# Moving norms, copies and transposes to other places in the attention step of a transformer block

## The chip, the cores and the metric

The kernel runs on one core of one Trainium2 chip. The metric is the device time of one launch in microseconds. Before the change it is 1027.97 us, the median of three runs (1027.09 to 1028.59).

## The reference

The block has an attention with relative positions and a feed-forward part with a router; 16 sequences of 512 tokens, 128 features.

```python
def reference(x, W_q, ..., rel_k_table, rel_v_table, router_w, router_bias, sw1, sw3, sw2, ew1, ew2):
    # attention: 16 heads of 8 features, causal
    scores = einsum('bhqd,bhkd->bhqk', Qh, Kh)
    scores = (scores + einsum('bhqd,qkd->bhqk', Qh, rel_k)) / sqrt(8)     # rel_k: distance clipped to -2..2
    attn = softmax(where(causal, scores, -1e9))
    out = einsum('bhqk,bhkd->bhqd', attn, Vh) + einsum('bhqk,qkd->bhqd', attn, rel_v)
    attention = out @ W_o + b_o
    # feed-forward: a shared expert and 2 of 8 routed experts
    shared = silu(xf @ sw1) * (xf @ sw3) @ sw2
    s = sigmoid(xf @ router_w.T)            # top 2 of s + router_bias; gates are the two s, normalised
    routed = sum over experts of gate * (gelu(xf @ ew1[e]) @ ew2[e])
    # the block
    x = x + layernorm(attention(layernorm(x)))
    x = x + layernorm(shared + routed of layernorm(x))
```

## The kernel before

The kernel has two parts, one after the other. The attention part runs 19 steps (t0 = 0 to 18; every engine runs its own list through `steps`). In a step four stages work on four different sequences: F (sequence t0: first norm, queries, keys), A (t0 - 1: the row maxima of the scores), B (t0 - 2: the exponentials and the products with the values) and C (t0 - 3: the last products, the output projection, the second and third norm, the router's logits). Steps 3 to 15 hold all four stages. Steps 0 to 2 lack the later ones, 16 has no F, 17 has B and C, 18 has C alone. Each engine follows its list in written order; engines wait for each other by semaphores (`S[...]`).

TensorE runs 20 rounds per step (`step(st)` in its part). Round r makes two score units of stage A (`s_unit`, `s_part`, `s_masks`: s(2r), s(2r+1), scores for the maxima) and two of stage B (`e_unit`, `e_part`: e(2r), e(2r+1), scores for the exponentials). After the rounds with r mod 5 = 1, 2 and 4 it adds products with the values (`av_part`, groups of four heads). Ahead of a round stand the other uses of PSUM that the dictionary `AT` puts there: `xT` (transposes of the first norm), `q`, `k`, `v0`, `e_sums`, `s_tok`, `m0` and `m1` (transposes of half the maxima), `av0` to `av3`, `oT`, `oproj`, `xn2`, `logits`.

Score units go through rings of three PSUM banks: s(i) takes the bank that the maximum of s(i-3) frees, e(i) the one that the exponential of e(i-3) frees; `v0` and `oproj` take turns in the first ring, `xT`, `oT`, `q` and `k` in the second. The smaller results share one bank (`misc`), in the order e_sums, av2, m1, av3, s_tok, av0, m0, av1, xn2, logits; each use waits until the one before has been copied out.

VectorE takes the 40 maxima of a step (`s_max`, called by `maxima(lo, hi)`). Between them stand: `ln1_bn` and `aggregate(st1)`, the statistics of the first norm; `max_half`, which turns half of the maxima into what the exponentials subtract (m16) and into differences (d01); `values_out`; `s_tok_out`; `y_out`, `y_bn` and `aggregate(st2)`, the second norm's statistics; `x1_bn` and `aggregate(st3)`, the third's; and `av_tok_out`, which for odd groups also writes `o_tok`. In steps 17 and 18 parts of the router's gates follow (`gates_scores`, `gates_second`, `gates_shares`).

ScalarE takes the 40 exponentials (`exps(lo, hi)`) and between them copies results out of PSUM: `s_rows_out`, `mT_out` (m0, m1), `av_out`, `v_out`, `xT_out`, `oT_out`, `q_out`, `k_out`, `kd_out`, `xn2T_out`, `logits_out`, and `p_near_exp`, an exponential of d01.

GpSimd zeroes what lies beyond the diagonal in the exponentials (`mask_tiles`, 20 masks per step, `masks(lo, hi)`) and does the norms: `normalise` waits for the statistics that `aggregate` announces and then runs four operations (L621 var, L622 subtract, L624 power, L626 multiply). It also does `split` (the low halves of q and k), `near_products` and `near_half`.

SP issues the loads that lay out q and k for the next step (`stacks_out`, after `split`), the rows of maxima (`maxima_out`, after `mT_out`) and the shifted values.

Of the kernel before, what the change touches and what calls it, by code (L numbers as in the profile page):

```python
# [16 lines left out]
NSEQ, SEQ = 16, 512  # L17
# [27 lines left out]
AT = {"e_sums": 1, "av2": 2, "m1": 4, "v0": 5, "av3": 6, "xT": 6, "s_tok": 7, "oT": 7, "q": 9,  # L45
      "k": 10, "oproj": 11, "av0": 14, "m0": 15, "av1": 17, "xn2": 18, "logits": 19}
# [6 lines left out]
def ring_order(uses, units):  # L53

    return [what for _, what in sorted([(2 * AT[w] - 0.5, w) for w in uses] + [(i, f"{units}{i}") for i in range(NUNIT)])]

# [96 lines left out]
EARLY = NSEQ - 2  # L153
HIDDEN = 5
LAG = 5
FIRST = 5
# [67 lines left out]
def block_kernel(nc, x, W_q, b_q, W_k, b_k, W_v, b_v, W_o, b_o, rel_k, rel_v,  # L224
                 router_w, router_bias, sw1, sw3, sw2, ew1, ew2, out):
    ctx = ExitStack()
    with ctx:  # L227
# [69 lines left out]
        s_tok = sb("s_tok", [P, 2, NT, H])  # L297
# [19 lines left out]
        oT = sb("oT", [P, SEQ])  # L317
# [10 lines left out]
        xn2 = y  # L328
# [234 lines left out]
        def _(pool):  # L563
# [115 lines left out]
            def step(st):  # L679
                own.begin(st)  # L680

                def masks(lo, hi):
                    if st.B:
                        mask_tiles(st, lo, hi)

                if st.B:
                    near_half(st, st.b, 1)
                masks(0, 3)
                if st.F:
                    normalise(st, st.f, xn[:, :, :], tiles(xr[:, st.seq(st.f), :]), mv1, var1, rs1,  # L690
                              "stats1").then_inc(S["xn_ready"], 1)
                masks(3, 10)
                if st.F:
                    split(st)
                if st.t0 == 0:
                    masked_columns()
                masks(10, 12)
                if st.C:
                    own.mark(normalise(st, st.c, y[:, :, :], y[:, :, :], mv2, var2, rs2, "stats2"))
                    own.settle()  # L700
                    xv = xr[:, st.seq(st.c), :]
                    pool.tensor_tensor(xv, xv, y[:, :, :].rearrange("p i d -> p (i d)"),
                                       ALU.add).then_inc(S["x1_ready"], 1)
                if st.t0 == 1:
                    selectors()
                masks(12, 15)
                if st.t0 == NSEQ + 2:
                    low_half(Ffn(0), 0)
                if st.C:
                    normalise(st, st.c, xn2[:, :, :], tiles(xr[:, st.c, :]), mv3, var3, rs3,  # L710
                              "stats3").then_inc(S["xn2_ready"], 1)
                masks(15, 16)
                if st.F:
                    near_products(st)
                masks(16, 20)
                if st.A:
                    near_half(st, st.a, 0)
# [45 lines left out]
        def _(act):  # L763
# [103 lines left out]
            def xn2T_out(st):  # L867

                act.wait_ge(S["misc_full"], st.misc("xn2") + 1)
                act.copy(xn2T[:, :], ps_misc[:, :]).then_inc(S["misc_free"], 1)  # L870
# [42 lines left out]
            def step(st):  # L913
                def exps(lo, hi):

                    if st.B:
                        for i in range(lo, hi):
                            exp_unit(st, i)
# [6 lines left out]
                exps(2, 3)  # L925
                if st.B:
                    p_near_exp(st, st.b, 1)
                exps(3, 7)
                if st.B:
                    mT_out(st, st.b, 1)  # L930
                exps(7, 9)
# [18 lines left out]
                exps(20, 24)  # L950
                if st.F:
                    kd_out(st, 0)
                exps(24, 25)
                exps(25, 30)
                if st.F:
                    kd_out(st, 1)
                exps(30, 31)
                if st.B:
                    av_out(st, st.b, 1)
                exps(31, 32)  # L960
                if st.A:
                    mT_out(st, st.a, 0)
                exps(32, 35)
                if st.A:
                    p_near_exp(st, st.a, 0)
                if st.t0 == NSEQ + 2:
                    ffn_part(Ffn(0), 0, FIRST)
                if st.C:
                    xn2T_out(st)
                exps(35, 37)  # L970
                if st.C:
                    logits_out(st)
                exps(37, 39)
                if st.B:
                    av_out(st, st.b, 2)
                exps(39, 40)
# [47 lines left out]
        def _(dve):  # L1024
# [72 lines left out]
            def ln1_bn(st):  # L1097

                dve.wait_ge(x_loaded[min(st.t0, 2)], 16)
                need(dve, S["xn_ready"], st.at(st.f, 1))  # L1100
                bn(xr[:, st.seq(st.f), :], st1)
# [181 lines left out]
            def step(st):  # L1283
                own.begin(st)

                def maxima(lo, hi):
                    if st.A:
                        for i in range(lo, hi):
                            s_max(st, i)

                if st.F:
                    ln1_bn(st)
# [6 lines left out]
                if st.t0 == NSEQ + 1:  # L1299

                    dve.wait_ge(S["misc_free"], Step(NSEQ).misc("logits") + 1)
                    gates_scores(0, EARLY)
                maxima(3, 7)
                if st.F:
                    aggregate(st1, mv1, "stats1")
                maxima(7, 9)
                maxima(9, 10)
                if st.A:
                    values_out(st)
                maxima(10, 11)  # L1310
                if st.t0 == NSEQ + 2:
                    split_weights()
# [7 lines left out]
                maxima(11, 13)  # L1320
                if st.t0 == NSEQ + 1:
                    gates_second(0, EARLY)
                maxima(13, 18)
                if st.A:
                    s_tok_out(st)
                maxima(18, 22)
# [6 lines left out]
                maxima(23, 24)  # L1333
                if st.A:
                    max_half(st, st.a, 0)
                maxima(24, 25)
                if st.t0 == NSEQ + 1:
                    gates_shares(0, EARLY)
                maxima(25, 28)
                if st.B:  # L1340
                    av_tok_out(st, st.b, 0)
                maxima(28, 30)
# [4 lines left out]
                maxima(30, 32)  # L1347
                if st.C:
                    aggregate(st3, mv3, "stats3")
                maxima(32, 36)  # L1350
                if st.B:
                    av_tok_out(st, st.b, 1)
                maxima(36, 40)
# [477 lines left out]
```

## Time and profile before

| | us |
|---|---|
| median of three runs (1027.09 to 1028.59) | 1027.97 |
| profiled execution | 1024.06 |
| its span, first to last instruction | 1022.3 |
| TensorE busy in the span | 886.1 (87%) |
| VectorE busy | 840.7 (82%) |
| GpSimd busy | 728.1 (71%) |
| ScalarE busy | 672.2 (66%) |

The profile counts the time in which an engine has an instruction of its own at work; waiting is not counted. Shares over the whole span mix the attention part with the feed-forward part. How long one step of the attention is, and which engine waits for which in it, is read from the order of the instructions in time.

### The profile page before, as it was taken

The numbers are of one execution on the slowest core, as the hardware profiler recorded it, in microseconds if no ns is written. First come the engines' busy times: TensorE is split into PE (matmuls) and PEld (weight loads), VectorE is DVE, ScalarE is ACT, GpSimd is POOL, SyncE is SP. The second block draws the span as 40 slices with busy tenths as digits, with TensorE's granted clock in tenths as the row PEclk, the third lists the DMA queues.
The fourth block names the chain that finished last, engine by engine and source line by source line (L and its number), as shares of the span: only waits on it lengthen the run. The fifth ranks groups of instructions, "written<-read, shape, count | busy, mean of one in ns | idle before, by whom it ended". The sixth has DMA issues, their size and how long they took to land. (4 is left out here: it accounts for less than half of the span.)

```text
span 1022.3 us, 23461 instructions
## 1 busy us (share of the span) xinstructions
PE 886.1 (87%) x7655; PEld 515.8 (50%) x7655; DVE 840.7 (82%) x1948; ACT 672.2 (66%) x1305; POOL 728.1 (71%) x940
## 2 busy tenths in 40 slices
PE   2778889889889899898988988987668999999995
PEld 0324444444444444444444444432257888787784
DVE  5578888888988888888888898888558888888884
ACT  2038677777676776767777767666256767767674
POOL 4135686866867768678686686665367898998987
PEclk9959999999999999999999999999879999999998
DMA  2710110111101101011010110102314555546541
GB/s 49 172 44 33 36 45 32 48 34 41 47 32 45 42 33 51 29 44 45 31 48 33 42 48 30 45 20 57 122 63 135 178 158 176 163 146 181 158 165 31
DMA packets 64004, 74.93 MB, mean 73 GB/s; under 512 B 10032, under 2 KB 39600, under 8 KB 63904
## 3 DMA queue, kind: packets, MB, share of 16 engines
q1 hardware_dynamic: 61536, 73.17, 22.5%
q8 instruction: 56, 0.92, 0.4%
q10 hardware_dynamic: 2368, 0.48, 0.3%
q14 instruction: 44, 0.36, 0.1%
HBM read 43.75 MB, written 8.65 MB: 51 GB/s over the span
## 5 line engine op out<-in xcount | busy, mean ns | idle before, releaser
L1129 DVE TENSOR_REDUCE mx<-ps_s 128x1 f32<-128x512 f32 (+2 forms) x640 | 409.4, 682 | 82.8 <-PE ps_s L1541 82.3
L800 ACT ACTIVATE prob<-ps_e 128x512 f32<-128x512 f32 x640 | 349.5, 606 | 101.6 <-PE ps_e L1498 101.4
L642 POOL TENSOR_SCALAR_AFFINE_SELECT prob<-prob 128x516 f32<-128x516 f32 (+1 forms) x320 | 174.8, 571 | 139.6 <-ACT prob L800 139.6
L1520 PE MATMUL ps_s<-ks,qs 63*128 63x512 f16 (+3 forms) x1024 | 224.7, 312 | 47.0 <-DVE mx L1129 31.9
L1498 PE MATMUL ps_e<-qs,ks 64*128 64x512 f16 (+3 forms) x1024 | 210.6, 304 | 3.7 <-ACT prob L800 1.7
L722 POOL TENSOR_TENSOR hidden_low<-hidden,hidden_high 128x512 fp32r<-128x512 f32 x144 | 189.8, 1341 | 22.3 <-ACT hidden_high L990 21.0
L1558 PE MATMUL ps_av<-prob,vp 128*32 128x512 f32 (+3 forms) x2048 | 181.5, 450 | 4.3 <-POOL prob L642 4.2
L1520 PEld LDWEIGHTS ps_s<-ks,qs 63*128 63x128 f16 x1024 | 67.2, 95 | 183.6 <-DVE mx L1129 82.1
L990 ACT CAST hidden_high<-hidden 128x512 fp32r<-128x512 f32 x160 | 98.5, 615 | 60.5 <-DVE hidden L1438 27.0
L1541 PE MATMUL ps_s<-masked_at,below_r 64*128 64x128 bf16 (+3 forms) x640 | 103.6, 211 | 0.0
L1541 PE MATMUL ps_s<-masked_at,below 64*128 64x130 bf16 (+3 forms) x640 | 91.8, 213 | 0.0
L1498 PEld LDWEIGHTS ps_e<-qs,ks 64*128 64x128 f16 x1024 | 67.9, 94 | 29.9 <-ACT prob L800 18.5
L1442 DVE TENSOR_TENSOR hidden<-gate_rows,ps_e 128x512 f32<-128x512 f32 x96 | 62.9, 680 | 13.7 <-ACT ps_e L1006 13.4
L1558 PEld LDWEIGHTS ps_av<-prob,vp 128*32 128x32 f32 x2048 | 47.3, 109 | 52.5 <-issue 27.3
L1541 PEld LDWEIGHTS ps_s<-masked_at,below_r 64*128 64x128 bf16 x640 | 59.9, 97 | 18.3 <-issue 2.0
L1006 ACT ACTIVATE ps_e<-ps_e 128x512 f32<-128x512 f32 x96 | 55.8, 581 | 8.0 <-PE ps_e L1675 8.0
L1541 PEld LDWEIGHTS ps_s<-masked_at,below 64*128 64x128 bf16 x640 | 53.1, 97 | 13.4 <-issue 2.2
L672 POOL TENSOR_TENSOR v_near<-v_near,p 128x256 f32<-128x256 f32 x64 | 39.1, 632 | 18.8 <-ACT p L892 12.4
L624 POOL TENSOR_TENSOR rs<-var,neg_half 128x4 f32<-128x4 f32 x48 | 48.9, 1020 | 3.8
L621 POOL TENSOR_SCALAR var<-mv 128x4 f32<-128x4 f32 x48 | 10.1, 210 | 53.2 <-DVE mv L1092 50.9
L1566 PEld LDWEIGHTS ps_misc<-ident,av_s 128*128 128x128 f32 x256 | 27.7, 144 | 32.5 <-issue 29.3
L1566 PE MATMUL ps_misc<-ident,av_s 128*128 128x128 f32 x256 | 43.1, 292 | 1.0 <-ACT av_s L865 1.0
(188 smaller groups left out, 1857.2 us busy)
## 6 DMA issues: line engine op xcount, KB each, us to landing
gate_rows<-gates_dram SPq DMA_DIRECT2D x128, 256.0 KB, 3.6
qs<-qh SPq DMA_DIRECT2D x128, 32.0 KB
qs<-ql SPq DMA_DIRECT2D x128, 32.0 KB
xnT_dram<-oT SPq DMA_DIRECT2D x16, 256.0 KB, 2.0
xeT<-xnT_dram SPq DMA_DIRECT2D x16, 256.0 KB, 2.7
out<-result SPq DMA_DIRECT2D x16, 256.0 KB, 2.3
v_near<-v_back SPq DMA_DIRECT2D x16, 254.0 KB
ks<-kh SPq DMA_DIRECT2D x124, 32.0 KB
```

The costliest lines, as they stand in the source:

```text
L642: pool.affine_select(out=v, in_=v, compare_op=ALU.is_ge, fill=0.0, base=-2, pattern=cols, channel_multiplier=-1).then_inc(S["p_masked"], 1)
L722: pool.tensor_tensor(hidden_low[hid(f, i)][:, :].bitcast(F32R), hidden[hid(f, i)][:, :], hidden_high[hid(f, i)][:, :], ALU.subtract).then_ ...
L800: act.activation(prob[g % 2][:, u, b, :], ps_e[bank][:, :], ACT.Exp, scale=SCALE).then_inc(S["e_done"], 1)
L990: act.copy(hidden_high[hid(f, i)][:, :].bitcast(F32R), hidden[hid(f, i)][:, :]).then_inc(S["high_ready"], 1)
L1006: act.activation(front[k % 4][:, :], front[k % 4][:, :], ACT.Gelu).then_inc(S["act_ready"], 1)
L1129: dve.tensor_reduce(out, src, AX.X, ALU.max).then_inc(s_free[bank], 1)
L1442: dve.tensor_tensor(hidden[hid(f, i)][:, :], gate_rows[:, k, :], front[k % 4][:, :], ALU.mult).then_inc(S["hidden_ready"], 1)
L1498: last = pe.matmul(scores[:, at:at + WIDTH[kt]], ks[par][rows, pr, P * kt:P * kt + P], qs[par][rows, pr, P * kt:SEQ], start=True, stop=True)
L1520: pe.matmul(scores[:, at:at + P * (qt + 1)], qs[par][rows, 2 * g + off, P * qt:P * qt + P], ks[par][rows, 2 * g + off, 0:P * (qt + 1)], st ...
L1541: last = pe.matmul(diagonals(both[b], u, part), (below if b == part else below_r)[rows, :], columns, start=False, stop=(part == 1))
L1558: last = pe.matmul(ps_av[32 * j:32 * j + 32, P * kt:SEQ], vp[par][:, kt, 4 * g + j, :], prob[g % 2][:, u, j % 2, at:at + w], start=(kt == ...
L1566: last = pe.transpose(dst(i), src(i), unit)
```

## The change

The change moves places in the four hand-written lists and in `AT`. On TensorE `s_tok` goes from round 7 to 10, `av0` from 14 to 11 and `m0` from 15 to 16. On GpSimd the first norm moves ahead by one mask, the second by two, the third by one. On ScalarE `p_near_exp` and `mT_out` of stage B move ahead by one exponential, `kd_out` 0 ahead by two, `kd_out` 1 and `mT_out` of stage A behind by two, `xn2T_out` ahead of the other `p_near_exp`, `logits_out` behind by two, and the last `av_out` behind the last exponential. On VectorE `ln1_bn` goes from the head of the step to behind maximum 5, `s_tok_out` behind maximum 18, `max_half` of stage A behind maximum 24 with `av_tok_out` 0 after it, `aggregate(st3)` ahead by one maximum, `av_tok_out` 1 by two, and `gates_second` (step 17 alone) ahead of `av_tok_out` 3. The feed-forward loop is the same in both kernels. Cut to what is moved:

```diff
-AT = {"e_sums": 1, "av2": 2, "m1": 4, "v0": 5, "av3": 6, "xT": 6, "s_tok": 7, "oT": 7, "q": 9,
-      "k": 10, "oproj": 11, "av0": 14, "m0": 15, "av1": 17, "xn2": 18, "logits": 19}
+AT = {"e_sums": 1, "av2": 2, "m1": 4, "v0": 5, "av3": 6, "xT": 6, "oT": 7, "q": 9, "s_tok": 10, "k": 10,
+      "oproj": 11, "av0": 11, "m0": 16, "av1": 17, "xn2": 18, "logits": 19}
...
-                masks(0, 3)
+                masks(0, 2)
                 if st.F:
                     normalise(st, st.f, xn[:, :, :], tiles(xr[:, st.seq(st.f), :]), mv1, var1, rs1,
                               "stats1").then_inc(S["xn_ready"], 1)
-                masks(3, 10)
+                masks(2, 10)
                 if st.F:
                     split(st)
...
-                masks(10, 12)
                 if st.C:
                     own.mark(normalise(st, st.c, y[:, :, :], y[:, :, :], mv2, var2, rs2, "stats2"))
...
-                masks(12, 15)
+                masks(10, 14)
                 if st.t0 == NSEQ + 2:
                     low_half(Ffn(0), 0)
                 if st.C:
                     normalise(st, st.c, xn2[:, :, :], tiles(xr[:, st.c, :]), mv3, var3, rs3,
                               "stats3").then_inc(S["xn2_ready"], 1)
-                masks(15, 16)
+                masks(14, 16)
...
                 exps(0, 2)
                 if st.A:
                     s_rows_out(st)
-                exps(2, 3)
                 if st.B:
                     p_near_exp(st, st.b, 1)
-                exps(3, 7)
+                exps(2, 6)
                 if st.B:
                     mT_out(st, st.b, 1)
-                exps(7, 9)
+                exps(6, 9)
...
-                exps(20, 24)
+                exps(20, 22)
                 if st.F:
                     kd_out(st, 0)
-                exps(24, 25)
-                exps(25, 30)
+                exps(22, 32)
                 if st.F:
                     kd_out(st, 1)
-                exps(30, 31)
                 if st.B:
                     av_out(st, st.b, 1)
-                exps(31, 32)
+                exps(32, 33)
+                if st.t0 == NSEQ + 2:
+                    ffn_part(Ffn(0), 0, FIRST)
+                exps(33, 34)
                 if st.A:
                     mT_out(st, st.a, 0)
-                exps(32, 35)
+                exps(34, 35)
+                if st.C:
+                    xn2T_out(st)
+                exps(35, 36)
                 if st.A:
                     p_near_exp(st, st.a, 0)
-                if st.t0 == NSEQ + 2:
-                    ffn_part(Ffn(0), 0, FIRST)
-                if st.C:
-                    xn2T_out(st)
-                exps(35, 37)
+                exps(36, 39)
                 if st.C:
                     logits_out(st)
-                exps(37, 39)
+                exps(39, 40)
                 if st.B:
                     av_out(st, st.b, 2)
-                exps(39, 40)
...
-                if st.F:
-                    ln1_bn(st)
                 maxima(0, 2)
...
-                maxima(3, 7)
+                maxima(3, 6)
+                if st.F:
+                    ln1_bn(st)
+                maxima(6, 7)
                 if st.F:
                     aggregate(st1, mv1, "stats1")
...
                 maxima(10, 11)
+                if st.t0 == NSEQ + 1:
+                    gates_second(0, EARLY)
+                maxima(11, 12)
                 if st.t0 == NSEQ + 2:
                     split_weights()
                 if st.C:
                     av_tok_out(st, st.c, 3)
...
-                maxima(11, 13)
-                if st.t0 == NSEQ + 1:
-                    gates_second(0, EARLY)
-                maxima(13, 18)
+                maxima(12, 19)
                 if st.A:
                     s_tok_out(st)
-                maxima(18, 22)
+                maxima(19, 22)
...
-                maxima(23, 24)
+                maxima(23, 25)
                 if st.A:
                     max_half(st, st.a, 0)
-                maxima(24, 25)
                 if st.t0 == NSEQ + 1:
                     gates_shares(0, EARLY)
-                maxima(25, 28)
                 if st.B:
                     av_tok_out(st, st.b, 0)
-                maxima(28, 30)
+                maxima(25, 30)
...
-                maxima(30, 32)
+                maxima(30, 31)
                 if st.C:
                     aggregate(st3, mv3, "stats3")
-                maxima(32, 36)
+                maxima(31, 34)
                 if st.B:
                     av_tok_out(st, st.b, 1)
-                maxima(36, 40)
+                maxima(34, 40)
```

## Rows read from the trace of the kernel before

**Rows 1.** VectorE in order of time: start us, length us, instruction, count, [idle before].
```profile
274.95 1.27 DVE L1129 TENSOR_REDUCE mx<-ps_s 128x1 f32<-128x512 f32 x2
...
277.70 0.68 DVE L1129 TENSOR_REDUCE mx<-ps_s 128x4 f32<-128x512 f32 x1
...
315.61 0.86 DVE L1087 BATCH_NORM_STATS2 st<-xr 128x6 f32<-128x128 f32 x4
316.38 1.27 DVE L1129 TENSOR_REDUCE mx<-ps_s 128x1 f32<-128x512 f32 x2
...
606.72 1.27 DVE L1129 TENSOR_REDUCE mx<-ps_s 128x1 f32<-128x512 f32 x2
```
**Rows 2.** Busy time in five stretches of one step's length, their sum and mean.
```profile
sum 207.10, PE 186.80 PEld 93.74 DVE 180.29 ACT 150.29 POOL 153.24; mean PE 37.36 PEld 18.75 DVE 36.06 ACT 30.06 POOL 30.65
```
**Rows 3.** TensorE in order of time, round 2 of the step.
```profile
278.44 0.28 PE L1520 MATMUL ps_s<-ks,qs 63*128 63x256 f16 x1 [0.23 <-DVE mx L1129]
```
**Rows 4.** Order of time, VectorE, ScalarE, TensorE: head of the same step.
```profile
280.79 0.69 DVE L1129 TENSOR_REDUCE mx<-ps_s 128x1 f32<-128x512 f32 x1 [0.34 <-PE ps_s L1541]
...
285.48 0.68 DVE L1129 TENSOR_REDUCE mx<-ps_s 128x1 f32<-128x512 f32 x1
...
277.81 0.26 ACT L892 ACTIVATE p<-d 128x64 f32<-128x64 f32 x1 [1.44 <-DVE d L1158]
...
280.52 0.60 ACT L800 ACTIVATE prob<-ps_e 128x512 f32<-128x512 f32 x1 [0.99 <-PE ps_e L1498]
281.11 0.58 ACT L885 COPY mT<-ps_misc 8x512 f16<-8x512 f16 x1
...
280.69 0.39 PE L1566 MATMUL ps_misc<-ident,m 128*8 128x128 f16 x4
```
**Rows 5.** Order of time, VectorE, GpSimd, TensorE: the first norm of that step.
```profile
281.40 0.37 DVE L1092 BATCH_NORM_AGGREGATE mv<-st 128x2 f32<-128x6 f32 x4
...
281.98 0.19 POOL L621 TENSOR_SCALAR var<-mv 128x4 f32<-128x4 f32 x1
...
285.46 1.01 POOL L642 TENSOR_SCALAR_AFFINE_SELECT prob<-prob 128x516 f32<-128x516 f32 x2
...
285.65 0.63 PE L1566 MATMUL ps_e<-ident,xn 128*128 128x128 f32 x4 [0.91 <-ACT prob L800]
```
**Rows 6.** Order of time, TensorE: the transposes s_tok, the keys.
```profile
287.87 0.46 PE L1566 MATMUL ps_misc<-ident,s_rows 64*128 64x64 f32 x4
...
293.81 1.12 PE L1586 MATMUL ps_e<-xnT,wk 128*128 128x512 f32 x2 [0.34 <-ACT qf L823]
```
**Rows 7.** Order of time, VectorE, GpSimd, ScalarE, TensorE: the tail of that step.
```profile
307.09 0.38 DVE L1092 BATCH_NORM_AGGREGATE mv<-st 128x2 f32<-128x6 f32 x4
...
307.66 0.20 POOL L621 TENSOR_SCALAR var<-mv 128x4 f32<-128x4 f32 x1 [1.24 <-DVE mv L1092]
...
306.40 0.56 ACT L885 COPY mT<-ps_misc 8x512 f16<-8x512 f16 x1
...
308.07 0.66 PE L1566 MATMUL ps_misc<-ident,av_s 128*128 128x128 f32 x4
...
311.35 0.63 PE L1566 MATMUL ps_misc<-ident,y 128*128 128x128 f32 x4 [0.75 <-POOL y L626]
```
**Rows 8.** One line's instructions: duration in ns, shortest, median, longest; first and last start.
```profile
L1158 DVE SCALAR_TENSOR_TENSOR d<-m,s_tok x64: 177/194/1077, 55.0 to 687.6; 128x32 f32<-128x32 f16 x64
```
**Rows 9.** VectorE in order of time, first maxima of step 2.
```profile
71.26 1.29 DVE L1129 TENSOR_REDUCE mx<-ps_s 128x1 f32<-128x512 f32 x2 [2.67 <-PE ps_s L1541]
```
**Rows 10.** Order of time, VectorE and TensorE, step 17.
```profile
700.16 0.62 DVE L1260 SCALAR_TENSOR_TENSOR sel<-one,sel 128x448 f32<-128x448 f32 x1
...
704.32 0.62 DVE L1263 TENSOR_TENSOR one<-one 128x448 f32<-128x448 f32 x1
...
707.70 0.69 DVE L1197 TENSOR_TENSOR y<-ps_s,bo 128x512 f32<-128x512 f32 x1 [2.76 <-PE ps_s L1606]
...
700.38 0.93 PE L1566 MATMUL ps_e<-ident,o_tok 128*128 128x128 f32 x4 [2.92 <-DVE o_tok L1189]
```

More of the change, by code:

```diff
@@ L1302, in step @@
                     gates_scores(0, EARLY)
-                maxima(3, 7)
+                maxima(3, 6)
+                if st.F:
+                    ln1_bn(st)
+                maxima(6, 7)
                 if st.F:
                     aggregate(st1, mv1, "stats1")
-                maxima(7, 9)
-                maxima(9, 10)
+                maxima(7, 10)
                 if st.A:
```

## The prediction, made before the changed kernel was run

> **What bounds the kernel now.** I read four views: the busy time by stretches, the instructions of each engine in order of time over one step, the same for the last steps, and single lines with their shortest and longest durations. The attention part runs 19 steps; the thirteen of them with t0 = 3 to 15 hold all four stages and are alike: the first maximum of a step starts at 274.95, the next step's at 316.38, one seven steps on at 606.72 [rows 1]. A step is 41.43 us. In it TensorE is busy 37.36, VectorE 36.06, GpSimd 30.65 and ScalarE 30.06 us [rows 2]. No engine is full: VectorE and TensorE wait for each other by turns, and only an instruction on that alternating chain is worth its time.
>
> The hand-over sets the walk below. Maxima follow each other by 0.59 to 0.60 (two take 1.27, one 0.68). The score bank that a maximum frees lets TensorE's half round start 0.74 after the maximum started (277.70 to 278.44) [rows 1, 3]. So VectorE work that stands ahead of a maximum can stop TensorE, and TensorE's extra work (transposes, projections) stops VectorE one round later. The feed-forward loop is not touched by the diff; I carry it over unchanged.
>
> **The change, part by part.** No instruction is added or dropped; places change. I walk one full step with t = 0 at its first maximum and name the gain by which a point comes earlier than before, counted from the step's start.
>
> Head, VectorE. ln1_bn leaves the place ahead of maximum 0: 0.77 gained (315.61 to 316.38) [rows 1]. It comes back ahead of maximum 6, where VectorE now waits 0.34 for TensorE [rows 4]. The half maximum runs from 1.2 to 2.76 (276.15 to 277.70 before), maxima 2 to 5 and av_tok_out end at 5.44, ln1_bn at 6.23; round 3 is done at 6.01, so maximum 6 starts at 6.23, 0.39 later than its old 5.84. Gain after it: about 0.4.
>
> Head, ScalarE. p_near_exp moves one exponential ahead, mT_out too. ScalarE runs in written order, so what stands behind a copy whose input is not ready waits. p_near_exp starts 2.86 after maximum 0 (277.81), because the half maximum ends then; ScalarE already waits 1.44 [rows 4]. Now exponential 2 is behind it and starts at 3.03; TensorE's e5 needs its bank and can go at 3.03 + 0.65 = 3.68, where VectorE's maximum 2 (2.76 + 0.74) allows 3.50: 0.17. mT_out started 0.42 after the m transposes (280.69 to 281.11), and exponential 6 ran before it, at 280.52 [rows 4]. Now exponential 6 is behind it. The transposes follow round 3, at 5.93; the copy starts at 6.35, exponential 6 at 6.81, e9 at 7.46. Maximum 6 would allow 6.23 + 0.74 = 6.97. So 0.49 is lost, and it passes on to the values of round 5 and to their copies: maximum 10 starts at 11.40, against 10.53 (285.48) + 0.77 before [rows 4]. Gain: about -0.1. The head pays back all that it won.
>
> First norm. GpSimd starts it one mask earlier in its order, but 0.58 after the statistics (281.40 to 281.98) [rows 5] it was already only just free: it is the statistics that set it, and they keep their place behind maximum 6. The move ahead is worth nothing by itself. The x transposes follow 3.67 after its start, at 11.07, and TensorE waits less (0.91 before [rows 5]) only because it comes later; round 6 ends at 12.66, gain 0.1. Masks 2 and 3 (two took 1.01 [rows 5]) now run behind the norm and end 0.6 before TensorE's first value product of that group needs them. That slack is their cover; without it they would cost at most one mask.
>
> s_tok. Its four transposes (0.46 from first to last, about 0.4 of issue) leave round 7 [rows 6] and stand ahead of k in round 10, where TensorE waited 0.34 for ScalarE's qf [rows 6]. There they cost 0.05. s_tok_out goes behind maximum 18 and waits 0.2. Gain from round 7 on: 0.5. av0 moves from round 14 to 11, where TensorE runs ahead of y_out anyway: free. Maximum 24 moves ahead of the half maximum; VectorE's sum is the same and TensorE's wait goes from round 13 to round 14 (1.6 there). Gain at maximum 28: 0.37.
>
> Second and third norm. Masks 10 and 11 no longer stand ahead of the second norm; by the walk it is then set by its statistics and starts 0.9 earlier, but x1_bn did not wait for it. The third norm is the one that pays: it waited 1.24 for stats3, and TensorE waited 0.75 for it [rows 7]. The statistics go one maximum (0.60) earlier, which with the gain so far makes 0.95: 31.98 on VectorE, 32.55 on GpSimd (0.57 later, 307.09 to 307.66), xn2 transposed at 36.25. Masks 10 to 13 end 0.6 before they are needed.
> Against this stands mT_out(a, 0), now behind exponential 33, with kd_out(1), av_out(b, 1) and two exponentials ahead: it ran 1.7 before av1 needed the bank (306.40 and 308.07) [rows 7], and now ends at 33.73, where TensorE would be at 33.56: 0.2, inside the time to xn2. Round 18 ends at 37.49, maximum 38 starts at 39.31, the next step at 40.54. The step becomes 40.54: 0.89 less.
>
> SP's queue loses nothing: kl is ready 0.5 earlier, and the stack loads, mT rows and xnT rows behind it keep their order. kd_out(1) and logits_out later, and av_out(b, 2) behind the last exponential: each still ends 0.8 or more before its reader, no cost; beyond that, its delay in full.
>
> Bounds of the step. Below: the two ScalarE holds cost nothing, 40.54 - 0.66 = 39.9. Above: nothing is won, 41.4. I take 40.54, since the hand-over rule fits the rows to 0.01.
> VectorE's two small steps of the half maximum are a further unknown: d took 0.18 to 1.08 us, median 0.19 [rows 8]; they already meet GpSimd's work twice in a step, and I keep today's lengths.
>
> Thirteen steps: 13 x 0.89 = 11.6 gained.
> Step t0 = 16 has no first norm: there is no ln1_bn to take from its head (0.6 of the thirteenth gain falls away), and both ScalarE holds stay (0.6 with its lighter rounds). Loss 1.2, between 0.3 and 1.6.
> Start: in steps 1 and 2 ln1_bn lay in a wait (2.67 before the second's maximum 0 [rows 9]); now it delays the norm by 0.77 less the 0.4 of s_tok, on the way to the next loads. Loss 0.5, between 0 and 1.5.
> Step t0 = 17 has no maxima, so what stands between them follows directly. gates_second now precedes av_tok_out(c, 3). It takes 700.16 to 704.94, 4.78 [rows 10]. Queued behind it are that call's four operations, the last of them o_tok, for which TensorE already waits 2.92 at the o transposes; TensorE is in order, so all rounds from 7 on wait, and y, which VectorE awaits 2.76 at 707.70 [rows 10], comes later by as much. No cover is left. Masks 10 and 11 behind the second norm add at most 1.01, less 0.7 by which that norm starts sooner. Loss 5.1, between 3 (if slack later in the step takes some) and 5.8.
>
> Sum: -11.6 + 1.2 + 0.5 + 5.1 = -4.8 us. The profiled execution took 1024.06 (span 1022.3), which makes 1019.3; it lies 0.4% under the median of the runs, 1027.97, so for that: 1023.
>
> **The rivals.**
> 1. Forecast: step about 40.5, the t0 = 17 loss in full: 1023, own range 1018 to 1027.
> 2. The holds on ScalarE are covered (exponential 6 and 2 not needed in time by TensorE): step 39.9. 13 x 0.66 = 8.6 and about 0.6 more in step 16: 1014. For it: ScalarE waits 0.99 ahead of exponential 6 today [rows 4], so it is not short of time. Against: e9 cannot have a bank before.
> 3. The wait only moves: the tail's 0.5 is eaten at av1, step 40.9: 1028.
> 4. Slower: ScalarE's in-order holds grow. The place is mT_out(b, 1), p_near_exp(b, 1) and mT_out(a, 0). If they hold the exponentials 0.9 more per step than walked, the step is 41.4 and only the losses stay: 1028 + 6.8 = 1035. It decides from 0.4 more per step on (then 1028). For it: the three copies now have almost no slack. Against: VectorE keeps 5 us of waits per step that can take some.
> 5. VectorE's small operations collide more with GpSimd's moved norms. If each half maximum meets one more full wait of the kind that made d 1.08, less what it meets now, about 0.65 a step: 1023 + 8.5 = 1032.
> Of the rule behind this, the Trainium skill (SBUF — State Buffer, Who interferes with whom) says that an instruction of VectorE with two SBUF inputs and one of GpSimd that reads SBUF exclude each other for a whole instruction; by that rule the spread of d is waiting, and the outcome is rival 5.
> The trace agrees in so far as d spreads from 0.18 to 1.08 [rows 8]; that the collisions grow is not shown.
> 6. The change doesn't do what it says: the norms don't start sooner, since each waits for its statistics. For the first norm I hold this true; for the third it would leave the step at 41.0: 1029.
>
> **How the numbers follow.** Chances: 1 (1023) 0.45; 2 (1014) 0.17; 3 and 6 (1028, 1029) 0.17; 4 (1035) 0.15; 5 (1032) 0.06. A measurement here can tell 0.2%, about 2 us, from no change: faster is under 1025.9, slower over 1030.0. Of case 1, four fifths lie under 1025.9 (0.36), with case 2: 0.53, and a share of 3 and 6: 0.55. Slower: 4 and 5 and a little of 6: 0.24. Same: 0.21. The range leaves out the ends of cases 2 and 4: 1014 to 1034.
>
> **What would show it.** Right: maximum 0 to maximum 0 about 40.5 in t0 = 3 to 15; ScalarE idle ahead of mT_out(b, 1) and TensorE's e9 waiting for ScalarE; var of the first norm still 0.58 behind its statistics; no wait of 0.75 ahead of xn2; s_tok inside the wait for qf; o transposes of t0 = 17 waiting about 7.7. Wrong: the step at 41 or more with av1 or e9 waiting long, or under 40 with e9 on time; or an o wait in t0 = 17 that is made up before the step's end.

## The result and the profile after

| | before | after |
|---|---|---|
| median of the timed runs, us | 1027.53 (1026.19 to 1028.59) | 1017.00 (1015.60 to 1019.57) |
| ratio, 95% interval | | 0.9905 (0.9889 to 0.9921) |
| profiled execution, us | 1024.06 | 1017.21 |
| its span | 1022.3 | 1015.5 |
| TensorE, VectorE, GpSimd, ScalarE busy | 886.1, 840.7, 728.1, 672.2 | 877.0, 830.3, 727.5, 674.1 |

The change makes the kernel faster by 10.5 us, where 4.8 was forecast (1023; the range 1014 to 1034 holds 1017). The two profiled executions differ by 6.8 only.

By the places in time, from the start of a step's first maximum to the next one's, the 6.8 is made of: start +0.5 (forecast +0.5); the 13 full steps 14.5 less (forecast 11.0 up to this point, 11.6 less the 0.6 that falls away at step 16's head); step 16 +0.5 (forecast 0.6); step 17, last maximum to last exponential, +6.5 (40.6 to 47.1, forecast 5.1). What follows is the same to 0.1.

Busy time of the kernel after, one full step, columns as in [rows 2]; the number ahead of the last two is the granted clock of TensorE:

```profile
310.99:351.30 40.31, 36.50 (x411) 18.39 (x412) 35.29 (x91) 30.25 (x62) 30.57 (x46) 1.00 0.12 41
```

The step is 40.31 (41.43 in [rows 1]). VectorE is busy 0.77 less [rows 2] although it runs the same instructions. VectorE of the kernel after in order of time, y of two steps, then the half maximum of stage A and o_tok of the tail:

```profile
333.39 0.68 DVE L1194 TENSOR_TENSOR y<-ps_s,bo 128x512 f32<-128x512 f32 x1
...
337.14 0.27 DVE L1151 SCALAR_TENSOR_TENSOR m<-mx,s_best 128x32 f16<-128x32 f32 x1
337.44 0.29 DVE L1155 SCALAR_TENSOR_TENSOR d<-m,s_tok 128x32 f32<-128x32 f16 x2
...
345.58 0.42 DVE L1186 TENSOR_TENSOR o_tok<-num,rden 128x256 f32<-128x256 f32 x1
...
373.69 0.68 DVE L1194 TENSOR_TENSOR y<-ps_s,bo 128x512 f32<-128x512 f32 x1
```

The two d take 0.29 here; the longest of [rows 8] were of this place. GpSimd beside it: m (to 337.41) ends just behind the subtract of the second norm (to 337.36), d starts behind both, and the power that follows does not hold d up.

```profile
336.32 1.04 POOL L622 TENSOR_TENSOR y<-y,mv 128x512 f32<-128x512 f32 x1
337.44 1.07 POOL L624 TENSOR_TENSOR rs<-var,neg_half 128x4 f32<-128x4 f32 x1
```

TensorE and ScalarE of the kernel after, head and tail of that step:

```profile
317.49 0.57 ACT L884 COPY mT<-ps_misc 8x512 f16<-8x512 f16 x1 [1.27 <-PE ps_misc L1560]
...
318.61 0.33 PE L1492 MATMUL ps_e<-qs,ks 64*128 64x384 f16 x1 [0.83 <-ACT prob L799]
322.19 0.63 PE L1560 MATMUL ps_e<-ident,xn 128*128 128x128 f32 x4 [0.43 <-ACT prob L799]
347.05 0.63 PE L1560 MATMUL ps_misc<-ident,y 128*128 128x128 f32 x4 [0.29 <-POOL y L626]
```

The hold that the prediction named is there: ScalarE idles 1.27 ahead of mT_out(b, 1), and e9 waits 0.83 for the exponential behind it. The wait ahead of xn2 is 0.29 instead of 0.75 [rows 7]. Step 17 of the kernel after, TensorE and VectorE, and the busy time of the stretch from the one to the other:

```profile
691.80 1.08 PE L1560 MATMUL ps_e<-ident,o_tok 128*128 128x128 f32 x4 [7.37 <-DVE o_tok L1186]
...
700.71 0.69 DVE L1194 TENSOR_TENSOR y<-ps_s,bo 128x512 f32<-128x512 f32 x1 [9.06 <-PE ps_s L1600]
...
691.80:700.71 8.91, 8.65 (x50) 4.22 (x51) 0.00 (x0) 5.16 (x10) 1.69 (x3) 0.50 0.01 2
```

The o transposes wait 7.37 (forecast 7.7; 2.92 in [rows 10]). From their start to y 8.91 us go by; before it was 7.32 [rows 10]. The granted clock of this stretch is 0.50 (0.77 before): TensorE, after it had stood idle for 7.4 us, ran at 1.2 GHz all through it.

### The profile page after: what moved, and what is told of

Its sections match the earlier page's. It is cut to its first block and busy times, and to the rows that moved or that the text cites. A ratio compares the mean times of both kernels' runs of the same rounds, so it can differ in the third digit from the quotient of the medians.

```text
span 1015.5 us, 23461 instructions
## 1 busy us (share of the span) xinstructions
PE 877.0 (86%) x7655; PEld 513.7 (51%) x7655; DVE 830.3 (82%) x1948; ACT 674.1 (66%) x1305; POOL 727.5 (72%) x940
## 5 line engine op out<-in xcount | busy, mean ns | idle before, releaser
L1514 PE MATMUL ps_s<-ks,qs 63*128 63x512 f16 (+3 forms) x1024 | 223.5, 311 | 40.5 <-DVE mx L1126 28.8
L1492 PE MATMUL ps_e<-qs,ks 64*128 64x512 f16 (+3 forms) x1024 | 206.1, 305 | 19.7 <-ACT prob L799 18.5
L1535 PE MATMUL ps_s<-masked_at,below_r 64*128 64x128 bf16 (+3 forms) x640 | 101.2, 211 | 0.0
L621 POOL TENSOR_SCALAR var<-mv 128x4 f32<-128x4 f32 x48 | 10.2, 214 | 66.0 <-DVE mv L1089 64.7
L672 POOL TENSOR_TENSOR v_near<-v_near,p 128x256 f32<-128x256 f32 x64 | 39.0, 631 | 19.3 <-ACT p L891 12.9
L1560 PE MATMUL ps_misc<-ident,av_s 128*128 128x128 f32 x256 | 42.4, 290 | 1.2 <-ACT av_s L864 1.0
```

The source lines that it names most:

```text
L1492: last = pe.matmul(scores[:, at:at + WIDTH[kt]], ks[par][rows, pr, P * kt:P * kt + P], qs[par][rows, pr, P * kt:SEQ], start=True, stop=True)
L1514: pe.matmul(scores[:, at:at + P * (qt + 1)], qs[par][rows, 2 * g + off, P * qt:P * qt + P], ks[par][rows, 2 * g + off, 0:P * (qt + 1)], st ...
L1535: last = pe.matmul(diagonals(both[b], u, part), (below if b == part else below_r)[rows, :], columns, start=False, stop=(part == 1))
L1560: last = pe.transpose(dst(i), src(i), unit)
```

## The experiments

My theory after the two traces had three parts: (1) the in-order copies of ScalarE cost what the prediction walked; (2) the small steps m, d and o_tok wait for GpSimd's wide operations, and the new places miss them; (3) the order in step 17 costs 5 to 6.5. Rivals: the holds are covered further on; the lengths are none of the place's doing; step 17 makes up its loss. "Step" is the time from a first maximum to the next in steps with the clock at 1.00; "step 17" is last maximum to last exponential; both from the profile. "Less" and "more" are of medians: against 1017.00 for versions of the kernel after, against the kernel before run beside them (1026.86) for its versions.

| kernel | median us | ratio to before | 95% | step | step 17 |
|---|---|---|---|---|---|
| before, again | 1025.85 | 0.9987 | 0.9972 to 1.0002 | 41.42 | 41.6 |
| after, again | 1015.65 | 0.9901 | 0.9877 to 0.9925 | 40.32 | 44.4 |
| after, gates_second back | 1011.60 | 0.9852 | 0.9831 to 0.9872 | 40.31 | 40.4 |
| after, ScalarE's head back | 1008.49 | 0.9839 | 0.9817 to 0.9862 | 39.85 | 44.7 |
| after, mT_out alone back | 1010.04 | 0.9831 | 0.9806 to 0.9856 | 39.85 | 45.4 |
| after, max_half back | 1024.49 | 0.9976 | 0.9963 to 0.9988 | 40.50 | 44.8 |
| after, ln1_bn back | 1017.67 | 0.9912 | 0.9890 to 0.9934 | 40.43 | 47.1 |
| before with s_tok | 1020.69 | 0.9931 | 0.9911 to 0.9951 | 41.03 | 40.7 |
| before with GpSimd's list | 1024.28 | 0.9973 | 0.9964 to 0.9982 | 41.22 | 39.8 |
| before with stats3 | 1021.13 | 0.9940 | 0.9925 to 0.9954 | 41.15 | 40.7 |
| after, both of the first two undone | 1004.75 | 0.9788 | 0.9772 to 0.9804 | 39.83 | 40.3 |
| the same, gates later | 1001.68 | 0.9757 | 0.9735 to 0.9779 | 39.84 | 37.1 |

**Step 17.**

```diff
-                maxima(10, 11)
-                if st.t0 == NSEQ + 1:
-                    gates_second(0, EARLY)
-                maxima(11, 12)
+                maxima(10, 12)
...
+                if st.t0 == NSEQ + 1:
+                    gates_second(0, EARLY)
                 maxima(12, 19)
```

> The changed kernel with gates_second back behind av_tok_out(c, 3), nothing else. Theory (the order of step 17 costs all that it lost): last o_tok of t0 = 17 comes 4.8 us earlier after the last maximum (14.0 instead of 18.8), TensorE waits about 2.9 instead of 7.4 ahead of the o transposes, and the 1.6 that the transposes and the projection behind that wait took longer goes too: 6.4 less, about 1010.6. Rival 1: the 1.6 has another cause and stays: 4.8 less, about 1012.2. Rival 2: the gates end later in return and the step's end hangs on them: no difference, 1017.

Measured: 5.4 less. TensorE and VectorE of this kernel in step 17:

```profile
686.34 1.08 PE L1559 MATMUL ps_e<-ident,o_tok 128*128 128x128 f32 x4 [2.68 <-DVE o_tok L1186]
...
693.64 0.69 DVE L1194 TENSOR_TENSOR y<-ps_s,bo 128x512 f32<-128x512 f32 x1 [2.60 <-PE ps_s L1599]
```

The wait is back at 2.7 and the stretch to y at 7.30. Rival 2 falls. The time lies between theory and rival 1, and a second execution of the kernel after says why: its step 17 took 44.4, the first one's 47.1. Its o transposes and y:

```profile
689.97 1.08 PE L1560 MATMUL ps_e<-ident,o_tok 128*128 128x128 f32 x4 [6.49 <-DVE o_tok L1186]
...
697.60 0.69 DVE L1194 TENSOR_TENSOR y<-ps_s,bo 128x512 f32<-128x512 f32 x1 [7.78 <-PE ps_s L1600]
```

The stretch to y takes 7.63 there, at a clock of 0.67. Up to the gates, that execution and the version with the order back run alike, both at 1.00 (the first execution at 0.67 and 1.3 later). Counted from the last maximum, the o transposes start at 17.83 and 13.13: the order alone costs 4.70 at that place and 4.0 at the end of the step. What the first execution lost beyond that, 2.7, came with the clock.

**ScalarE's head.**

```diff
+                exps(2, 3)
                 if st.B:
                     p_near_exp(st, st.b, 1)
-                exps(2, 6)
+                exps(3, 7)
                 if st.B:
                     mT_out(st, st.b, 1)
-                exps(6, 9)
+                exps(7, 9)
```

> The changed kernel with ScalarE's head of the step as before: p_near_exp(b, 1) behind exponential 2 and mT_out(b, 1) behind exponential 6, nothing else. Theory of the prediction (the two copies hold exponentials on the path, 0.17 + 0.49 per step): the wait of 0.83 ahead of e9 falls to about 0.3, the step becomes 39.65 to 39.8, 13 steps give 6.6 to 8.6 less: 1008 to 1011. Rival (what the head loses is waited for later in the step by TensorE anyway, at rounds 14 and 16): e9 comes earlier, but the step stays within 0.15 of 40.31: 1015 to 1019.

Measured: 8.5 less by the medians, 6.8 by the ratios; the step is 39.85, 0.46 shorter than 40.31. Thirteen steps make 6.0 and step 16 gives 0.9; in the profile another 2.4 lies in step 17, as much as two executions of the kernel after differ there. e9 no longer waits; TensorE's next waits in this kernel, and ScalarE ahead of exponential 6:

```profile
314.29 0.60 ACT L799 ACTIVATE prob<-ps_e 128x512 f32<-128x512 f32 x1 [0.99 <-PE ps_e L1493]
...
319.75 0.63 PE L1561 MATMUL ps_e<-ident,xn 128*128 128x128 f32 x4 [0.90 <-POOL xn L626]
```

The holds were real. Of the 0.66 walked, 0.2 was not to be had, because the x transposes then wait 0.90 for the first norm. To split the two copies, mT_out alone went back:

```diff
-                exps(2, 6)
+                exps(2, 7)
                 if st.B:
                     mT_out(st, st.b, 1)
-                exps(6, 9)
+                exps(7, 9)
```

> The changed kernel with mT_out(b, 1) alone back behind exponential 6, p_near_exp(b, 1) left ahead of exponential 2. The prediction's walk puts 0.49 of the two holds on mT_out and 0.17 on p_near_exp, and the second is in front of the first: what p_near_exp holds at e5 is passed on or hidden until e9. If the two add: step 40.31 less 0.3 to 0.4 = 39.9 to 40.0, 1011 to 1013. If only the later one counts: step 39.85, 1008. If p_near_exp is the larger: step over 40.1, 1014 to 1017.

Measured: 7.0 less, step 39.85. With the later hold gone the earlier one costs nothing; TensorE's e5 still waits 0.27 for ScalarE, and then no longer for ScalarE in the whole step, but 0.89 for the first norm:

```profile
313.31 0.28 PE L1492 MATMUL ps_e<-qs,ks 64*128 64x256 f16 x1 [0.27 <-ACT prob L799]
...
320.69 0.63 PE L1560 MATMUL ps_e<-ident,xn 128*128 128x128 f32 x4 [0.89 <-POOL xn L626]
```

**The half maximum.**

```diff
-                maxima(23, 25)
+                maxima(23, 24)
                 if st.A:
                     max_half(st, st.a, 0)
+                maxima(24, 25)
```

> The changed kernel with max_half(a, 0) back between maxima 23 and 24, nothing else. Theory (the two small steps m and d wait for GpSimd's subtract of the second norm when they fall into it): m or d of this half takes 0.7 to 0.9 us longer than the 0.27 and 0.29 now, VectorE's busy time of a step goes from 35.3 to about 36.05, and the step from 40.31 to between 40.5 and 41.0: 3 to 9 us more, 1020 to 1026. Rival of the prediction (their length does not depend on the place; the order of a maximum and the half maximum is neutral for VectorE's sum): d stays under 0.4, step 40.3, 1017.

Measured: 7.5 more (0.9976 against 0.9905), VectorE's step 36.6. VectorE and GpSimd of this kernel:

```profile
422.79 0.86 DVE L1151 SCALAR_TENSOR_TENSOR m<-mx,s_best 128x32 f16<-128x32 f32 x1
423.68 0.29 DVE L1155 SCALAR_TENSOR_TENSOR d<-m,s_tok 128x32 f32<-128x32 f16 x2
...
432.32 1.24 DVE L1186 TENSOR_TENSOR o_tok<-num,rden 128x256 f32<-128x256 f32 x1
```

```profile
422.56 1.04 POOL L622 TENSOR_TENSOR y<-y,mv 128x512 f32<-128x512 f32 x1
...
432.24 1.04 POOL L626 TENSOR_TENSOR y<-y,rs 128x512 f32<-128x512 f32 x1
```

m starts 0.23 after the subtract and ends 0.05 after it (423.65 and 423.60); now o_tok runs into the multiply too and takes 1.24. One place moved by 0.6 us, and 1.4 us of waiting came back. That it is waiting, all fourteen traces show: a d that starts inside the subtract (52 times) takes 1.03 and ends 0.05 after it; an o_tok that starts inside a mask, a multiply or a product of GpSimd (124 times) ends 0.27 to 0.28 after it by the median of each kind. A d that starts inside the power (144 times) takes 0.18 to 0.19, the median of [rows 8]. Busy time of three stretches of this kernel:

```profile
354.80:397.20 42.40, 39.61 (x412) 19.55 (x412) 36.25 (x91) 30.25 (x61) 30.72 (x46) 0.92 0.11 39
...
384.80:391.60 6.80, 6.80 (x48) 3.16 (x45) 5.05 (x18) 3.94 (x8) 6.23 (x11) 0.50 0.13 46
397.20:437.70 40.50, 36.86 (x411) 18.47 (x412) 36.63 (x91) 30.28 (x62) 30.53 (x46) 1.00 0.12 41
```

So the loss has two parts. Steps with the clock at 1.00 take 40.50, 0.19 over the kernel after, 2.5 in thirteen. In the profile the thirteen take 8.6 more; the other 6 come with TensorE's clock, which fell to 1.2 GHz in ten of the thirteen steps of this kernel; a step with 6.8 us of it (384.8 to 391.6) takes 42.4. In the 15 us before, TensorE had waited only twice, 0.52 and 0.43. Why it falls here and not in the kernel after is not settled.

**ln1_bn** back at the head of the step:

```diff
+                if st.F:
+                    ln1_bn(st)
                 maxima(0, 2)
...
-                maxima(3, 6)
-                if st.F:
-                    ln1_bn(st)
-                maxima(6, 7)
+                maxima(3, 7)
```

> The changed kernel with ln1_bn back at the head of the step. The prediction's walk: moving it gained 0.77 at maximum 0, of which 0.4 was left behind maximum 6; back at the head the hold at mT_out shifts with it, so the step grows by 0.4 to 0.77, to 40.7 to 41.1, less 1 in steps 1 and 2: 1021 to 1026. Rival (the head's waits for TensorE take it): step within 0.1 of 40.31, 1016 to 1017.

Measured: 0.7 more, inside the interval; the step 40.43, so the move is worth 0.12. The reason is the same kind of wait, the other way round. The half maximum at the head in this kernel, then in the kernel after:

```profile
312.30 0.19 DVE L1151 SCALAR_TENSOR_TENSOR m<-mx,s_best 128x32 f16<-128x32 f32 x1
312.53 0.71 DVE L1155 SCALAR_TENSOR_TENSOR d<-m,s_tok 128x32 f32<-128x32 f16 x2
```

```profile
312.42 0.67 DVE L1151 SCALAR_TENSOR_TENSOR m<-mx,s_best 128x32 f16<-128x32 f32 x1
313.12 0.86 DVE L1155 SCALAR_TENSOR_TENSOR d<-m,s_tok 128x32 f32<-128x32 f16 x2
```

GpSimd of the kernel after beside it:

```profile
311.82 1.22 POOL L672 TENSOR_TENSOR v_near<-v_near,p 128x256 f32<-128x256 f32 x2
...
313.20 0.73 POOL L676 TENSOR_TENSOR near<-v_near 128x256 f32<-128x256 f32 x1
```

Without ln1_bn ahead of it the half maximum starts some 0.75 sooner against these products, and 0.63 of that goes into m and d, which end just after a product (313.04) and the sum (313.93).

**Parts of the change alone, in the kernel before.** First s_tok:

```diff
-AT = {..., "xT": 6, "s_tok": 7, "oT": 7, "q": 9,
-      "k": 10, ...
+AT = {..., "xT": 6, "oT": 7, "q": 9,
+      "s_tok": 10, "k": 10, ...
...
-                maxima(13, 18)
+                maxima(13, 19)
                 if st.A:
                     s_tok_out(st)
-                maxima(18, 22)
+                maxima(19, 22)
```

> The kernel before with the transposes s_tok alone moved from round 7 to round 10 (ahead of k) and s_tok_out behind maximum 18. The prediction's walk: everything from round 7 on is 0.4 to 0.5 earlier and the tail keeps it: step 41.43 becomes 40.95 to 41.05, 13 steps 5 to 6 less: about 1021. Rival 1 (the tail waits for something that did not move, mT(a, 0) or the third norm): step within 0.1 of 41.43, 1026 to 1027. Rival 2 (the half maximum falls elsewhere against GpSimd's subtract): d of max_half(a, 0) is not 1.14 any more, and the step differs from 40.95 to 41.05 by that.

Measured: step 41.03, 6.2 less. As walked; d of the half maximum stays 1.14, so rival 2 falls. Then GpSimd's list alone, which is the four hunks of the change with `masks`:

> The kernel before with GpSimd's list of the changed kernel alone (first norm one mask ahead, second two, third one). The prediction: the first norm is still set by its statistics, the third waits for its own, the second starts up to 0.5 sooner and nobody waited for it: step 41.43, no difference, 1027. Rival 1 (VectorE's small steps wait for GpSimd's subtract): the subtract of the second norm ends 0.5 sooner, so d of max_half(a, 0) falls from 1.14 to about 0.6, the step by 0.1 to 0.5: 1021 to 1026. Rival 2 (masks behind the norms come too late for TensorE's value products): the step grows by up to 0.5: up to 1033.

Measured: step 41.22, 2.6 less. VectorE and GpSimd of this kernel:

```profile
300.49 0.86 DVE L1153 SCALAR_TENSOR_TENSOR m<-mx,s_best 128x32 f16<-128x32 f32 x1
301.38 0.29 DVE L1157 SCALAR_TENSOR_TENSOR d<-m,s_tok 128x32 f32<-128x32 f16 x2
...
300.26 1.04 POOL L622 TENSOR_TENSOR y<-y,mv 128x512 f32<-128x512 f32 x1
```

Nobody waited for the second norm, and its move pays all the same: its subtract ends sooner, and m and d together take 1.15, not the 1.35 (0.21 and 1.14) of before. Last, the third norm's statistics:

```diff
-                maxima(30, 32)
+                maxima(30, 31)
                 if st.C:
                     aggregate(st3, mv3, "stats3")
-                maxima(32, 36)
+                maxima(31, 36)
```

> The kernel before with aggregate(st3) alone one maximum sooner. The prediction: GpSimd waited 1.24 for stats3 and TensorE 0.75 for the third norm, so var and xn2 come 0.6 sooner and the step falls by 0.3 to 0.6, to 40.85 to 41.1: 1019 to 1023. Rival: TensorE's wait ahead of xn2 falls from 0.75 to 0.15, but another one behind it (logits, the next step's exponentials) takes it over: step over 41.3, 1025 to 1027.

Measured: step 41.15, 5.7 less; of the 0.60 won on GpSimd 0.28 reaches the step, 3.6 in thirteen; the profile doesn't place the rest. TensorE, VectorE and GpSimd of this kernel:

```profile
311.35 0.66 PE L1566 MATMUL ps_misc<-ident,y 128*128 128x128 f32 x4 [0.44 <-DVE num L1179]
...
311.59 1.44 DVE L1189 TENSOR_TENSOR o_tok<-num,rden 128x256 f32<-128x256 f32 x1
...
311.48 1.26 POOL L654 TENSOR_TENSOR e<-kd,qf 128x512 f32<-128x512 f32 x1
```

The wait ahead of xn2 passes to av_tok_out(b, 1), which frees the bank (0.44), and its o_tok meets GpSimd's product of kd and qf: it ends at 313.03, 0.29 after it. The change moves that call two maxima ahead; a part that the prediction gave no gain.

**The spread of the runs.** The two kernels as they are, once more:

> The kernel before once more, for its spread and a second profile. Theory 1 (the profiled execution of before was a short one among its runs): the profile and the single runs spread over 1024 to 1029, and a difference between a long and a short run sits in a few steps that are longer than 41.43, or at the start, not in all. Theory 2 (a profiled execution of this kernel is always some 3 us shorter than a timed one): the new profile again 1024, all timed runs 1026 to 1029.

> The changed kernel once more, for its spread and a second profile. If the 3.5 us by which the timed difference (10.5) exceeds that of the two profiled executions (6.8) lay with the executions of the kernel before, whose steps lose some clock now and then, the changed kernel's profile lies again among its runs, all 13 full steps at 40.31 with the clock at 1.00, the runs 1015 to 1020. If its first four runs were short ones by chance: median 1019 to 1021 and steps longer than 40.31 in the profile.

Measured: before 1022.85 to 1028.56, its profiled execution 1027.87; after 1013.97 to 1020.03, its profiled execution 1015.02 with every full step from the second on at 40.32 and none of them below clock 1.00. In the profile of before the 13 steps took 2.4 more than in the first one; one step of it:

```profile
109.40:152.90 43.50, 39.73 (x412) 18.99 (x412) 35.54 (x91) 30.40 (x62) 29.70 (x44) 0.95 0.11 37
```

So one execution of the kernel before differs from another by some 4 us, with the clock in single steps and in step 17. The pair of profiles differs by 6.8 the first time and 12.9 the second, 9.85 in the mean; the medians by 10.5 and 10.2. By places, the second pair has the start 0.0, the 13 full steps 16.7 less, step 16 +0.5, step 17 +2.8 and what follows +0.5.

**Without the losses.** gates_second and ScalarE's head undone together:

> The changed kernel with gates_second back behind av_tok_out(c, 3) and ScalarE's head as before, p_near_exp(b, 1) behind exponential 2 and mT_out(b, 1) behind exponential 6. If the two are independent, their differences add: 1017.0 - 5.4 - 8.5 = 1003.1. If the part of the second that lay in step 17 (2.4 us in its profile) is the same loss as that of the first: 1004 to 1006. Step 39.85 and last maximum to last exponential about 40.4 in both.

Measured: 1004.75, the second case. By places the two are independent: the steps are those of ScalarE's head back, step 17 that of gates_second back. What does not add is the loss of step 17 to the clock in the first profile of the kernel after, which each of the two had been credited with. Then, on top of that, the parts of the gates further back in step 17 (against the kernel with both undone):

```diff
-                if st.t0 == NSEQ + 1:
-                    dve.wait_ge(S["misc_free"], Step(NSEQ).misc("logits") + 1)
-                    gates_scores(0, EARLY)
                 maxima(3, 6)
...
                     av_tok_out(st, st.c, 3)
...
                 if st.t0 == NSEQ + 1:
-                    gates_second(0, EARLY)
+                    dve.wait_ge(S["misc_free"], Step(NSEQ).misc("logits") + 1)
+                    gates_scores(0, EARLY)
                 maxima(12, 19)
...
                     max_half(st, st.a, 0)
                 if st.t0 == NSEQ + 1:
-                    gates_shares(0, EARLY)
+                    gates_second(0, EARLY)
...
                 maxima(31, 34)
+                if st.t0 == NSEQ + 1:
+                    gates_shares(0, EARLY)
                 if st.B:
                     av_tok_out(st, st.b, 1)
```

> The changed kernel with ScalarE's head as before (as in the kernel with both undone) and, in step 17, gates_scores and gates_second behind av_tok_out(c, 3), gates_shares behind aggregate(st3). gates_scores (8.5 us) then no longer stands ahead of o_tok, but ahead of y. If TensorE's wait ahead of the o transposes (about 2.9) is what is left to win there: 2 to 3 under the kernel with both undone, 1002 to 1003. If gates_scores holds y and the second norm by as much, or the gates come late for their transposes in step 18: 1004 to 1008.

Measured: 1001.68, step 17 at 37.1 (gates_second stands behind y in this kernel, not behind av_tok_out(c, 3) as the expectation has it). The wait ahead of the o transposes is gone; TensorE's longest in that step is now for a mask behind the second norm:

```profile
692.96 1.93 PE L1552 MATMUL ps_av<-prob,vp 128*32 128x512 f32 x8 [5.45 <-POOL prob L642]
```

This version beats the kernel before by 2.4% and the changed one by 1.5%.

## Why the prediction was right in its sign and short in its size

**Right.** The bound: VectorE and TensorE in turn, no engine full. The hold at mT_out(b, 1): walked 0.49, 0.46 when undone. s_tok: walked 0.4 to 0.5, measured 0.40 alone. The first norm: var 0.56 behind its statistics, forecast 0.58. The o transposes' wait: 7.37 and 6.49 for 7.7. The start, +0.5 and 0.0 for 0.5, is not settled.

**Wrong in size: the lengths of the small steps.** "I keep today's lengths" is the step that failed, and with it the term 13 x 0.89 = 11.6 of the sum. m, d and o_tok read two operands from SBUF, and their length depends on where GpSimd's wide operations lie. Moved behind maximum 24, the half maximum of stage A takes 0.72 instead of 1.51 (from its first instruction to the next one behind it) and o_tok 0.42 instead of 0.80. The step is 1.12 shorter, not 0.89; put back, with m, d and o_tok at 2.39 together (2.15 before, 0.98 in the kernel after), 0.19 of the missing 0.23 returns: the step of 40.50 is then 0.04 from the 40.54 walked. The walk's own points (this step starts at 311.01) show the place:

```profile
322.48 1.28 DVE L1126 TENSOR_REDUCE mx<-ps_s 128x1 f32<-128x512 f32 x2
...
342.39 0.37 DVE L1089 BATCH_NORM_AGGREGATE mv<-st 128x2 f32<-128x6 f32 x4
```

Maximum 10 starts at 11.47 (walked 11.40); the third norm's statistics, behind the half maximum, at 31.38 (walked 31.98); xn2 at 36.04 (walked 36.25). From there to xn2 0.4 less was won than walked. The shorter half maximum is rival 5's mechanism with the sign that I had left out: I priced the meetings only as a loss. The Trainium skill (SBUF — State Buffer, Who interferes with whom) says that whoever issues first has the shared ports for the whole instruction and the other blocks. The trace agrees for the subtract and the multiply (m ends 0.05 after the one, 423.65; o_tok 0.28 after the other, 433.56) and does not for the power, beside whose 1.07 the two d took their 0.29.

**Terms inside the step that offset each other.** ln1_bn was walked at 0.77 and 0.4, and is worth 0.12; p_near_exp's hold was walked at 0.17, and is worth nothing; GpSimd's list at nothing, and is worth 0.21 in the kernel before; stats3 at 0.6, and alone gives 0.28. The sum came out nearer than its terms; that is luck.

**Step 17: right in kind, uncertain in size.** Walked 5.1. With the clock alike up to the gates, the order costs 4.70 at the o transposes, near the 4.78 of gates_second, and 4.0 at the end: "No cover is left" was not quite so, 0.7 is made up behind. The two pairs of profiles give 6.5 and 2.8: over that step the granted clock was 0.87 before and 0.75 after the first time, 0.75 and 0.77 the second.

**The base.** The sum was set against one profiled execution and its 4.8 taken off the median. That execution had lost less clock than most runs of its kernel, and the changed kernel lost none in its full steps. Of the missing 5.7, 2.0 is in the profiled pair: 3.5 more won in the full steps and 1.4 more lost in step 17. The other 3.7 lies between profile and runs. In the mean of the two pairs the full steps give 15.6, 4.6 more than walked: 3.0 by the shorter step (13 x 0.23), and the rest, near 1.6, is what the kernel before lost to the clock in them. That it is the clock is shown for the one longer execution that has a trace; for the timed ones it is inferred, and why the changed kernel keeps its clock in the full steps stays open.

## What to carry to other kernels

Before a list is reordered, lay GpSimd's wide operations beside VectorE's small two-operand ones: a place 0.6 us away can be worth more than the instruction itself. On an in-order engine, a copy moved ahead of work that was ready costs what it waits, and of several such holds in a row only the last may count. Take the base from several executions, and look at the stages in which the moved calls follow each other with nothing between them.

## What the runs showed of the hardware

A VectorE operation of 0.2 us with two SBUF inputs became as much as 0.86 (m) and 1.03 (d) beside a GpSimd subtract of 1.04 to 1.09, and o_tok of 0.42 became 1.24 beside a multiply, 1.44 beside a product of 1.26 and 0.80 beside a mask of 0.65; each ended with GpSimd's operation or up to 0.29 after it. A GpSimd power of four columns, as long as the subtract, held no d up. One stretch of 6.8 us at 1.2 GHz made a step 1.9 longer (42.4 against 40.5), and whether steps lose clock changed with a move of one maximum.
